# A state-space scan with tails of row norms: statistics of two of three norms moved to ScalarE, on a tail schedule of 61 states

## The diff under test

The active parts are these. The statistics of norms 1 and 3 of the 12 tail rows inside the loop leave VectorE: ScalarE's two copies out of PSUM also sum their rows, one small operation turns the two sums into a mean, one pass of squares of (mean - x) sums the squares, and the logarithm takes the division by 1024 in its scale. The result of the squares goes into the tile `l2` and is not read. Norm 2 stays on VectorE. The steps of a tail row are now given in one table of offsets over 61 steps (before: some 48), so that a row's end overlaps the beginning of the next row; GpSimd's norm 1 and sum `x2` are ten steps apart. Every second row of the norm ahead of chunk 2 and 3 is loaded into `cacc` instead of `xr`. The loads and projections of chunk 1 begin a few steps earlier, and the weights of `dt` are asked for three tiles ahead, not two. The list of four-scan groups whose products GpSimd makes, `PRODS`, is empty: all 256 products stay on VectorE, in the same buffers and order.

```diff
+PRODS = {}
...
-            ln_time[G(0, 2 + r // 2, 8 * (r % 2))] = (1, r)
+            ln_time[(32, 40, 48, 54)[r]] = (1, r)
...
-                xz_time[G(C - 1, 0, 0) + (66 + 4 * k if C == 1 else 3 + 6 * k)] = (C, k)
+                xz_time[G(C - 1, 0, 0) + (63 + 4 * k if C == 1 else 3 + 6 * k)] = (C, k)
...
+        def gp(w):
+
+            return w % 4 in PRODS.get(w // 64, ()) and (w // 64 == LASTC or w // 4 % NT < 12)
...
+        tail_row = {}
+        for c in range(1, NC):
+            for lt in range(4):
+                for what, o in (("tail1", 13), ("norm1", 15), ("x2", 25), ("tail2", 30), ("norm2", 32), ("l2t", 37),
+                                ("ffn", 40), ("empty", 42), ("tail3", 47), ("norm3", 49), ("sum", 57), ("store", 61)):
+                    tail_row[(what, G(c, 1 + 3 * lt, 0) + o)] = (c - 1, lt)
...
-            return (fb, mb, xr, da)[r] if c == 0 else (mb, xr)[r % 2]
+            return (fb, mb, xr, da)[r] if c == 0 else (mb, xr if c == 1 else cacc)[r % 2]
...
-            if c > 0 and it in (1, 4, 7, 10) and s == 15:
-                pool_norm1(e, c - 1, (it - 1) // 3)
-                pool_x2(e, c - 1, (it - 1) // 3)
-            if c > 0 and it in (2, 5, 8, 11) and s == 8:
-                pool_norm2(e, c - 1, (it - 2) // 3)
-            if s == 4 and n + 2 < NC * NT:
-                pool_wdt(e, n + 2)
+            if ("norm1", g) in tail_row:
+                pool_norm1(e, *tail_row[("norm1", g)])
+            if ("x2", g) in tail_row:
+                pool_x2(e, *tail_row[("x2", g)])
+            if ("norm2", g) in tail_row:
+                pool_norm2(e, *tail_row[("norm2", g)])
+            if s == 2 and n + 3 < NC * NT:
+                pool_wdt(e, n + 3)
...
-            e.copy(mx[:, n2 * 512:n2 * 512 + 512], bank_of[key][:, 0:CH]).then_inc(ac_g.sem, ac_emptied(*key))
+            e.activation(mx[:, n2 * 512:n2 * 512 + 512], bank_of[key][:, 0:CH], AF.Identity,
+                         accum_out=st[:, 32 + n2:33 + n2]).then_inc(ac_g.sem, ac_emptied(*key))
...
-            e.copy(fx[:, n2 * 512:n2 * 512 + 512], bank_of[key][:, 0:CH]).then_inc(ac_g.sem, ac_emptied(*key))
+            e.activation(fx[:, n2 * 512:n2 * 512 + 512], bank_of[key][:, 0:CH], AF.Identity,
+                         accum_out=st[:, 48 + n2:49 + n2]).then_inc(ac_g.sem, ac_emptied(*key))
...
+        def ac_row(e, c, lt, k):
+
+            o = 48 if k == 3 else 32
+            src = tail_set(c, lt)[2 if k == 3 else 0]
+            key = (c, lt, k)
+            e.wait_ge(ac_g.sem, ac_g.of("ffn" if k == 3 else "out", c, lt, 1))
+            e.activation(st[:, o + 2:o + 4], st[:, o:o + 2], AF.Identity, scale=1.0 / D,
+                         accum_out=st[:, o + 12:o + 13]).then_inc(ac_ln.sem, ac_ln.up("mean", *key))
+            e.wait_ge(ac_ln.sem, ac_ln.of("mean", *key))
+            e.activation(l2[:, 0:D], src[:, 0:D], AF.Square, bias=st[:, o + 12:o + 13], scale=-1.0,
+                         accum_out=st[:, o + 13:o + 14]).then_inc(ac_ln.sem, ac_ln.up("sq", *key))
+            e.wait_ge(ac_ln.sem, ac_ln.of("sq", *key))
+            e.activation(st[:, o + 15:o + 16], st[:, o + 13:o + 14], AF.Ln, bias=cone[:, 1:2],
+                         scale=1.0 / D).then_inc(ac_ln.sem, ac_ln.up("log", *key))
+            e.wait_ge(ac_ln.sem, ac_ln.of("log", *key))
+            e.activation(st[:, o + 14:o + 15], st[:, o + 15:o + 16], AF.Exp, scale=-0.5).then_inc(
+                ac_ln.sem, ac_ln.up("rstd", *key))
...
-            if c > 0 and it in (1, 4, 7, 10) and s == 13:
-                v_tail1(e, c - 1, (it - 1) // 3)
-            if c > 0 and it in (2, 5, 8, 11) and s == 6:
-                v_tail2(e, c - 1, (it - 2) // 3)
-            if c > 0 and it in (3, 6, 9, 12) and s == 8:
-                v_tail3(e, c - 1, (it - 3) // 3)
+            if ("tail2", g) in tail_row:
+                v_tail2(e, *tail_row[("tail2", g)])
```

More of the change, by code:

```diff
@@ L181, in build_nc @@
         po_cy = sig("po_cy")
+        po_pr = sig("po_pr")
         ac_set = sig("ac_set")
@@ L224, in lead, with home, hslot, sum_order @@
             return w * GW + GW - 1
+        def gp(w):
+            return w % 4 in PRODS.get(w // 64, ()) and (w // 64 == LASTC or w // 4 % NT < 12)
+        dv = [w for w in range(NG // GW) if not gp(w)]
+        dvi = {w: i for i, w in enumerate(dv)}
+        pw = [w for w in range(NG // GW) if gp(w)]
+        pwi = {w: i for i, w in enumerate(pw)}
+        def home(g):
+            w = g // GW
+            if not gp(w):
+                return hl, (dvi[w] % 2) * GW + g % GW
+            return hT, (g % NS // 8) * GW + g % GW
+        def hslot(g):
+            t, q = home(g)
+            return t[:, q * CH:(q + 1) * CH]
+        def sum_order(n):
+            c = n // NT
+            return ((0, 6), (1, 10), (2, 14), (3, 18))
+        sum_time = {n * NS + t: n * 4 + k for n in range(NC * NT) for k, t in sum_order(n)}
+        tail_row = {}
[4 more added lines that the diff above has]
+                    tail_row[(what, G(c, 1 + 3 * lt, 0) + o)] = (c - 1, lt)
         def tail_set(c, lt):
@@ L321, in sync_lnx @@
                 e.wait_ge(ac_silu.sem, ac_silu.of(0, 15))
+            elif r == 1:
+                e.wait_ge(ac_silu.sem, ac_silu.of(c - 1, 15))
             elif c == 2:
-                e.wait_ge(po_ln.sem, po_ln.of("norm", 1, 2 + r))
-            elif r == 0:
+                e.wait_ge(po_ln.sem, po_ln.of("norm", 1, 2))
+            else:
                 e.wait_ge(po_tail.sem, po_tail.of("x2", c - 3, 3))
-            else:
-                e.wait_ge(po_tail.sem, po_tail.of("out", c - 3, 3))
             t0 = c * CH + r * 128
@@ L358, in sync_xr @@
                 e.wait_ge(po_tail.sem, po_tail.of("out", c - 1, 3))
-            if lt == 0 and c + 2 < NC:
-                e.wait_ge(po_ln.sem, po_ln.of("norm", c + 2, 3))
+            if lt == 0 and c == 0:
+                e.wait_ge(po_ln.sem, po_ln.of("norm", 1, 3))
             t0 = c * CH + lt * 128
@@ L385, in sync_between @@
                     sync_sz_store(e, C, k // 2)
-            if c == 0 and (it, s) in ((1, 1), (1, 5), (2, 4), (2, 12)):
-                sync_lnx(e, 1, {(1, 1): 0, (1, 5): 1, (2, 4): 2, (2, 12): 3}[(it, s)])
+            if g in (0, 3, 43, 49):
+                sync_lnx(e, 1, (0, 3, 43, 49).index(g))
             if c < LASTC - 1 and (it, s) in ((12, 10), (13, 2), (13, 8), (14, 0)):
@@ L396, in sync_between @@
                     sync_ygl(e, c - 1, (it + 1) // 3)
-                if it in (3, 6, 9, 12) and s == 15:
-                    lt = (it - 3) // 3
+                if ("store", g) in tail_row:
+                    lt = tail_row[("store", g)][1]
                     sync_out(e, c - 1, lt)
@@ L491, in pool_dtw, with pool_prod @@
                 po_dt.sem, po_dt.up("w", n))
+        def pool_prod(e, g):
+            c, it, s = cis(g)
+            e.wait_ge(v_ss.sem, v_ss.of("scan", g))
+            if c < LASTC:
+                e.wait_ge(ac_carry.sem, ac_carry.of(lead(g // GW)))
+            if it == 0:
+                e.wait_ge(ac_g.sem, ac_g.of("crep", c, s))
+            e.tensor_tensor(hslot(g), hslot(g), crep[:, s * CH:(s + 1) * CH], ALU.mult).then_inc(
+                po_pr.sem, po_pr.up(g))
         def pool_carry(e, n):
@@ L652, in pool_between @@
                     pool_diag(e, c + 1, s)
[L653 to L656, removed]
+            if ("norm3", g) in tail_row:
+                pool_norm3(e, *tail_row[("norm3", g)])
+            if ("sum", g) in tail_row:
+                pool_sum(e, *tail_row[("sum", g)])
         def pool_program(e):
@@ L855, in pe_ysum @@
             w = g // GW
-            o = (g % (2 * GW)) * CH
-            if s == 0 and n >= 1:
+            first = s == sum_order(n)[0][0] * GW
+            if first and n >= 1:
                 e.wait_ge(v_ss.sem, v_ss.of("gate", n - 1))
[L859 to L863, removed]
+            if gp(w):
+                e.wait_ge(po_pr.sem, po_pr.of(g))
+                src = hslot(g)
+            else:
+                if g % GW == 0:
+                    e.wait_ge(v_cm.sem, v_cm.of(w))
+                o = ((dvi[w] % 2) * GW + g % GW) * CH
+                src = hm[:, o:o + CH]
+            e.matmul(psY[:, 0:CH], ident[:], src, start=first, stop=False).then_inc(pe_y.sem, pe_y.up(g))
+            if s == sum_order(n)[-1][0] * GW + GW - 1:
                 e.matmul(psY[:, 0:CH], ident[:], uslot(c, it), start=False, stop=True).then_inc(
@@ L922, in pe_between @@
                 pe_crep(e, c, s + 10)
-            if c > 0 and it in (2, 5, 8, 11) and s in (12, 13):
-                pe_l2t(e, c - 1, (it - 2) // 3, s - 12)
+            for h in range(2):
+                if ("l2t", g - h) in tail_row:
+                    pe_l2t(e, *tail_row[("l2t", g - h)], h)
             if g in dt_time:
@@ L949, in pe_between @@
                 pe_out(e, c - 1, (it - 1) // 3, (s - 3) // 4, (s - 3) % 4 // 2)
[L950 to L953, removed]
+            for h in range(2):
```

(66 more changed lines are left out.)

34 lines of the change are left out of this document (12 added, 22 removed).

## The program it belongs to

```python
x = x + _layernorm(attn_ref(_layernorm(x), W_in, conv_w, conv_b, W_x, W_dt, ...))
x = x + _layernorm(ffn_ref(_layernorm(x), W, b, logits, u))

def attn_ref(inputs, ...):               # D_MODEL 1024, D_INNER 2048, D_STATE 16
    x, z = split(inputs @ W_in)
    x = silu(conv4(x))
    dt_in, Bm, Cm = split(x @ W_x, [1024, 1040])
    dt = softplus(dt_in @ W_dt + b_dt)
    # x_t = exp(dt * A) * x_(t-1) + dt * B_t * u_t, per channel and state; y_t = sum_s C_t * x_t + u_t
    y = selective_scan(x, dt, -exp(A_log), Bm, Cm, 1)
    return (y * silu(z)) @ W_out

def ffn_ref(x, W, b, logits, u):
    idx = argmax(log_softmax(logits) - log(-log(u)))
    return x @ W[idx] + b[idx]

def _layernorm(x, eps=1e-5):
    m, v = mean(x), var(x)
    return (x - m) / sqrt(v + eps)
```

## Where the time went without the edit

| what | us |
|---|---|
| time, median of 3 (lowest to highest) | 1804.52 (1803.91 to 1804.77) |
| the profiled execution's own time | 1798.62 |
| its span on the slowest core, core 6 | 1797.0 |
| VectorE (DVE) busy | 1658.8, 92% |
| TensorE (PE) busy | 1423.3, 79% |
| ScalarE (ACT) busy | 1339.2, 75% |
| GpSimd (POOL) busy | 1045.6, 58% |

### Profiler output for the unedited kernel

The page is one execution under the profiler, slowest core; times in us unless marked ns, Lnnn a source line. Parts: engine busy times, 40 slices in busy tenths (PEclk is TensorE's granted clock), DMA queues, the critical chain, the costliest instruction groups (busy, mean ns, idle before and its releaser), DMA issues.

```text
span 1797.0 us, 38711 instructions; the slowest of 8 cores (1787.0 to 1797.0 us)
## 1 busy us (share of the span) xinstructions
PE 1423.3 (79%) x10935; PEld 807.3 (45%) x10935; DVE 1658.8 (92%) x1623; ACT 1339.2 (75%) x2437; POOL 1045.6 (58%) x1075
## 2 busy tenths in 40 slices
PE   5987787888878778797888787977897767677777
PEld 2443444444444445454455444444554444444443
DVE  6467999899999899999999998989999999999997
ACT  5588789898688778788778887877867566565653
POOL 3323578885486877877476778787535435444310
PEclk9988999899999898899999998989998797878899
DMA  9646365665532344361623343344342120211301
GB/s 164 102 82 113 72 95 90 107 105 106 109 66 56 61 85 74 68 107 36 137 50 74 57 83 65 71 81 83 61 71 48 31 54 16 57 33 19 77 4 47
DMA packets 94623, 131.05 MB, mean 73 GB/s; under 512 B 33108, under 2 KB 57940, under 8 KB 94420
## 3 DMA queue, kind: packets, MB, share of 16 engines
q0 software_dynamic: 36528, 73.84, 29.1%
q1 hardware_dynamic: 57892, 54.73, 10.6%
HBM read 179.30 MB, written 23.07 MB: 113 GB/s over the span
## 4 chain that ended last, share of the span: by engine, by line
PE 28%; DVE 24%; issue 18%; ACT 16%; POOL 9%; DMA 3%; DVEq 1%; ACTq 0%; POOLq 0%; SPq 0%
DVE hl L1439 16%; ACT da L1173 6%; PE psG L716 5%; PE psY L861 5%; PE psX L840 5%; DVE hm L1451 4%; PE psG L769 3%; PE psG L732 3%; DVE st L1342 2%; ACT L1173 2%; POOL mb L527 2%; DMA weff<-w_x 2%; POOL l L527 2%; PE psG L781 2%; ACT L1092 1%
## 5 line engine op out<-in xcount | busy, mean ns | idle before, releaser
L1439 DVE TENSOR_TENSOR_SCAN hl<-da,psX 128x512 bf16<-128x512 f32 x1024 | 1176.1, 1199 | 79.3 <-ACT da L1173 46.7
L1173 ACT ACTIVATE da<-dtt,pa 128x512 f32<-128x512 f32 x1024 | 716.7, 720 | 282.6 <-DVE hl L1439 280.3
L840 PE MATMUL psX<-diagB,wT 128*128 128x128 bf16 x4096 | 401.6, 229 | 226.1 <-DVE hl L1439 211.1
L840 PEld LDWEIGHTS psX<-diagB,wT 128*128 128x128 bf16 x4096 | 299.4, 102 | 400.1 <-issue 285.5
L1451 DVE TENSOR_TENSOR hm<-hl,crep 128x2048 bf16<-128x2048 bf16 x256 | 341.2, 1333 | 0.2 <-DVE hl L1439 0.2
L861 PE MATMUL psY<-hm,ident_sb 128*128 128x512 bf16 x1024 | 305.9, 427 | 0.0
L716 PE MATMUL psG<-hT,win 128*128 128x512 bf16 x896 | 234.7, 409 | 0.8 <-ACT zst L1092 0.8
L521 POOL TENSOR_TENSOR cacc<-cacc,lnb 128x512 f32<-128x512 f32 x144 | 200.7, 1393 | 21.4
L480 POOL TENSOR_TENSOR dtt<-dtt,sp 128x512 f32<-128x512 f32 x64 | 94.2, 1473 | 157.8 <-ACT sp L1157 134.4
L518 POOL TENSOR_SCALAR lnb<-craw,wcol 128x512 f32<-128x512 f32 x144 | 131.7, 914 | 79.8 <-ACT tails L1075 70.0
L847 PE MATMUL psX<-cb,ident_sb 128*128 128x1 bf16 x1536 | 152.0, 168 | 2.6 <-POOL cb L506 2.5
(11 more groups left out here) (182 smaller groups left out, 1903.4 us busy)
## 6 DMA issues: line engine op xcount, KB each, us to landing
win<-w_in POOLq DMA_DIRECT2D x112, 256.0 KB, 5.4
wdt<-w_dt POOLq DMA_DIRECT2D x64, 256.0 KB, 4.8
wxr<-w_x POOLq DMA_DIRECT2D x26, 512.0 KB, 6.5
xr<-x SPq DMA_DIRECT2D x20, 512.0 KB, 6.0
d_sz<-zst SPq DMA_DIRECT2D x64, 128.0 KB, 2.7
szl<-d_sz SPq DMA_DIRECT2D x64, 128.0 KB
y<-fb SPq DMA_DIRECT2D x13, 512.0 KB, 4.0
d_yg<-ygs SPq DMA_DIRECT2D x48, 128.0 KB, 3.1
```

Of the source, the lines that this page charges most:

```text
L840: mm = e.matmul(psX[g % NX][:, q * 128:(q + 1) * 128], wT[:, p * CH + q * 128:p * CH + (q + 1) * 128], diagB[:, s * CH + q * 128:s * CH + ...
L1173: e.activation(da[:, b:b + CH], dtt[:, p * CH:(p + 1) * CH], AF.Exp, scale=pa[:, it * 16 + s:it * 16 + s + 1]).then_inc(ac_da.sem, ac_da.u ...
L1439: e.tensor_tensor_scan(hl[:, q * CH:(q + 1) * CH], da[:, b:b + CH], psX[g % NX][:, 0:CH], 0.0, ALU.mult, ALU.add).then_inc(v_ss.sem, v_ss. ...
```

## A guess before measuring

VectorE was taken to set the pace, as long as ScalarE keeps its lead of four decays. The sum was 1804.5 - 37.5 + 8 = 1775 us, range 1762 to 1790 us.

## On the chip

New time over old: 0.9735, so faster.

The changed kernel takes 1754.77 us as the median of four executions (1751.76 to 1773.74), the kernel before 1804.22 us. The ratio is 0.9735, with a 95% interval of 0.9716 to 0.9755. One of the four, that of 1773.74 us, had a lower clock on one die and is not in the ratio.

A forecast was written before the change was run, and what follows sets the result against it.

The forecast's parts named there:

- The main cause: In 12 tail rows, the first and third statistics leave VectorE: 48 x 0.678 + 24 x 0.209 = 37.5 us saved.
- The stretch from 1300 us: 1300 to 1500 us, read as only tails beside the scan: VectorE busy 198.93 of 200 us, ScalarE 131.25.
- taking back 8 us for ScalarE: Dense chunks: ScalarE's new work, in bursts ahead of decays, costs about 0.5 us for each of 16 norms, 8 us.
- the longer tail: Tail schedule: it only moves waits of GpSimd and TensorE that VectorE hardly sees; no time was given.
- The danger that was named: Squares need another table: two 1.283 us loads at 24 norms, 62 us more on ScalarE, near 1817 us; slower 0.06.

## Looking back

### Why the prediction was wrong

The forecast was 1775 us, 1762 to 1790, and the time is 1754.77 us. The direction was right, and the gain of 49 us is far more than the 29 us forecast. Of the 20 us between, 8 were taken back for a cost that did not come, and some 11 came from a part of the change that was given no price.

The kernel works on four chunks of 512 tokens. The norms that were changed stand in the last three, eight in each; in the second and third, the dense ones, the projections of the next chunk run as well. ScalarE makes a decay for each scan of VectorE and can be four ahead, which is the store spoken of below. VectorE multiplies the results of each four scans by C in one product. The tail of a chunk, its norms, second linear layer and store, is put between the scans of the next one. A chunk's time is the median of the eight cores.

**The main cause was named rightly.** Moving the statistics of two of three norms off VectorE, which sets the pace, is most of the gain: made alone in the kernel before, it took 1762.38 us against 1803.61, 41 us less, and the chunks 36.9 us less in sum. The forecast price of what leaves VectorE was 37.5 us for 24 norms. In the last chunk, on core 4, the rows of VectorE's statistics and aggregates fell from 17.6 to 5.8 us, and the small gaps before the aggregates by 0.8 us: 12.6 us for eight norms, against 8 x 1.56 = 12.5 us by the forecast. (The stretch from 1300 us, which the forecast read as tails beside the scan alone, begins some 55 us before the last chunk, which starts at 1354.98 us on core 4.)

**The step that failed first: taking back 8 us for ScalarE.** The forecast had 0.5 us of new waits for decays for each of the 16 norms in the dense chunks. With the statistics alone moved, the scans' idle time behind decays went from 8.2 to 8.2 us in the second chunk and from 8.5 to 9.0 us in the third: half a microsecond in all. In the changed kernel it was 9.0 and 9.8 us, 2.1 us more than before. The work on ScalarE was about as large as forecast (34 us; its busy time rose from 1339.2 to 1372.3 us), so its size was not the fault. What was wrong was to price each block at a share of its length. The first pass of squares of a norm found the store of four decays full enough, and cost next to nothing; a second one did not: with the pass made twice the kernel took 1787.72 us, 25 us more, and its two dense chunks grew by 16.9 us, 1.06 us for each of 16 passes of 1.149 us with a sum of 0.19 us. Of these 16.9 us, 12.9 stand in the trace as longer waits for decays; where the rest comes from was not isolated. How near the first pass comes to that edge was not measured.

**The step that was missing: the start of the projections.** That the projections of the second chunk begin at step 63 of the first instead of 66 was told as part of the change and given no price. Alone it took the kernel before from 1803.61 to 1792.96 us. Before, the two Silus, with a table load of 1.28 us on either side, fell into the step of the softplus; ScalarE made no decay for 6.5 us, and VectorE stood still for some 2 us, eight times in the first chunk, 16.6 us in all. With the start alone moved one stall of 2.0 us is left there, but the products of VectorE in that chunk rose from 1.32 to 1.40 us each and took 5 us back. That this is a matter of place and not of an early start is shown by a start at step 68, two steps later than before: it gained as well, 1797.60 us against 1802.46. The total of VectorE's waits for decays, 46.7 us, had been read; where these waits lay had not: 28.1 us of them (the median of the cores) lie in the first chunk, which has no tail.

On table loads the Trainium skill, page "ScalarE: Activation LUTs", section "What ACT_TABLE_LOAD costs", puts a switch at about 1283 ns for the load and about 1380 ns for a drain. The load is 1283 ns in every trace here; the drain is not seen: on core 4 of the kernel before, at 270.32 us, the load begins 0.02 us after the softplus ends, and the Silu begins 0.02 us after the load. By the rows a pair of switches costs 2 x 1.28 us of ScalarE, and the measurement decides.

**The step that was right only in sum: the longer tail.** The forecast said that VectorE hardly sees the tail's new offsets. Between the run with the statistics alone moved (1762.38 us) and the changed kernel with the projections back at step 66 (1762.06 us), which differ by these offsets and the earlier loads, there is indeed no difference. But the chunks moved: 2.1 us less in the first, 2.8 and 5.0 us more in the two dense ones, 5.1 us less in the last, so that the forecast came out by luck, as losses met gains. In the dense chunks most of it is the products of VectorE, which went from 1.39 to 1.42 and from 1.35 to 1.45 us, 64 in each. In the last chunk they fell from 1.23 to 1.20 us, 1.8 us in all, and the waits for TensorE's input by 2.8 us; in the first the waits for decays fell by 4.9 us. A product takes 1.20 us alone: in the last chunk of the kernel before, 174 of them on the eight cores, which met no GpSimd instruction, took 1.190 to 1.205 us. It takes up to 2 us and more when a GpSimd instruction has just begun. In the kernel before, VectorE and GpSimd at one such place of the last chunk, core 4 (first VectorE's product, then GpSimd's sum):

```profile
1435.31 2.03 DVE L1451 TENSOR_TENSOR hm<-hl,crep 128x2048 bf16<-128x2048 bf16 x1
```

```profile
1434.98 1.27 POOL L480 TENSOR_TENSOR dtt<-dtt,sp 128x512 f32<-128x512 f32 x1 [11.56 <-ACT sp L1157]
```

In the changed kernel, at the same product, the order is the other way round, and it is GpSimd's sum that is stretched:

```profile
1409.61 1.20 DVE L1549 TENSOR_TENSOR hm<-hl,crep 128x2048 bf16<-128x2048 bf16 x1
```

```profile
1410.02 1.92 POOL L517 TENSOR_TENSOR dtt<-dtt,sp 128x512 f32<-128x512 f32 x1 [0.56 <-ACT sp L1215]
```

In the last chunk of core 4 the mean of the 64 products fell from 1.283 to 1.197 us with the whole change, and in the third chunk it rose from 1.332 to 1.442 us. The fall in the last chunk is not the tail's alone: with the statistics alone moved the mean was 1.23 us, and with the statistics put back in the changed kernel 1.22. No run moved a single GpSimd instruction by itself, so that the products are slowed by GpSimd is read from such places of the traces, and not isolated.

The Trainium skill, page "SBUF — State Buffer", section "Who interferes with whom", says that an element-wise VectorE operation with both inputs in SBUF contends with GpSimd's reads, and that the order of issue decides which one blocks. The trace agrees with both: 2.03 us against 1.20 for the product that came second, 1.92 against 1.27 for the sum that came second.

**The danger that was named did not come.** The forecast's strongest way to a slower kernel was that the squares need another activation table. They brought no further table load: 121 on each core before and after, 59 of them at the decays.

The two parts, each made alone, sum to 41 + 11 = 52 us, against 49 measured; the rest is within what the intervals of the runs leave open (half a per cent of 1800 us is 9 us). By the chunk times they sum to 36.9 + 7.7 = 44.6 us, against 45.7.

### What to carry to other kernels

Count what leaves the engine that sets the pace at its full duration, and ask of new work on the engine that feeds it whether the store of finished pieces still holds over the steps around it: here the work was nearly free while it held, and cost most of its length once it did not. Look where an engine's waits lie and not only at their sum: here eight equal waits at equal distance were a collision in the schedule, and a shift by three steps forward or two back took most of it away. A schedule that is judged by its whole time alone can hide a gain in one stage and a loss in another, so measure it by stage.

### What the runs showed of the hardware that was not expected

- A sum that ScalarE makes beside an activation brings an instruction of its own that reads the accumulator: 0.19 to 0.20 us each, on top of the activation (the 128x512 copies themselves went from 0.567 to 0.594 us into `fb` and from 0.577 to 0.589 us into `mb`).
- A long GpSimd instruction did not hold up a product of VectorE for all its length. In the last chunk of the kernel before, the products that began 0.66 us after GpSimd's norm of 128x1024 elements (3.77 us long) took 1.60 us and ended 1.5 us before the norm did; those that began 1.49 or 1.77 us after such a norm, and ran wholly inside it, took 1.20 us. In the last chunk of the changed kernel, where the product began 0.05 or 0.06 us after the norm, it was the norm that gave way: the product took 1.20 us and the norm 4.83.
- GpSimd's sum of 128x512 elements, 1.27 us by itself, took 1.92 us when a product of VectorE had begun 0.41 us before it.
